# Bias products of a 16-layer modulated convolution network: one product with the sum of three taps in place of three products

### Which function is being tuned?

```python
def _layer(x, style, w, b, mw, mb, typ):
    s = style @ mw.T + mb
    weight = SCALE * w * s[:, None, :, None]
    demod = lax.rsqrt(jnp.sum(weight * weight, axis=(2, 3)) + EPS)
    weight = weight * demod[:, :, None, None]
    if typ == 'same':
        out = jax.vmap(_conv_same)(x, weight) + b[None, :, None]
    elif typ == 'upsample':
        out = jax.vmap(_conv_up)(x, weight.transpose(0, 2, 1, 3)) + b[None, :, None]
        out = _blur(out, 2.0 * blur_k, (1, 1))
    elif typ == 'downsample':
        xb = _blur(x, blur_k, (2, 2))
        out = jax.vmap(_conv_down)(xb, weight) + b[None, :, None]
    return out
...
for i, typ in enumerate(('same', 'upsample', 'same', 'downsample')):
    out = _layer(out, style, weights[i], biases[i], mod_w[i], mod_b[i], typ)
...
x = x + _L0_cond_ref(x, cond_512, ...)   # and the same for L1, L2, L3
```

### Which lines change?

A new buffer `wts` holds, for the three layers that the bias steps use, the sum of the three taps. GpSimd fills it once per block with two additions of 64 partitions by 3 x 64 elements, at n = 4 for the first block and at step 21 of the 64 for the next ones. TensorE multiplies by it once where it multiplied three times and accumulated. It waits for `wts` in `BIAS_U`; GpSimd waits for the previous block's `BIAS_S` before it writes `wts` again.

```diff
+TAP_SUMS, FIRST_TAP_SUMS = 21, 4
...
+        wts = sb("wts", [C, 3, C])
...
                 elif stage == BIAS_U:
                     pe.wait_ge(s["bv1"], k + 1)
-                    for t in range(K):
-                        m = pe.matmul(fl[0:C, 0:NB], wT[:, k, LT[2], t, :], bv[:, 0, :],
-                                      start=(t == 0), stop=(t == K - 1), skip_group_check=True)
+                    pe.wait_ge(s["wts"], k + 1)
+                    m = pe.matmul(fl[0:C, 0:NB], wts[:, LT[2], :], bv[:, 0, :], start=True, stop=True, skip_group_check=True)
                     if k >= 1:
-                        for t in range(K):
-                            m = twice(NB, NB, wT[:, k, LT[0], t, :], bv[:, 2, :], t == 0, t == K - 1)
+                        m = twice(NB, NB, wts[:, LT[0], :], bv[:, 2, :])
                     m.then_inc(s["bp1"], 1)
                 elif stage == BIAS_S:
                     pe.wait_ge(s["bv2"], k + 1)
-                    for t in range(K):
-                        m = twice(512, NB, wT[:, k, LT[3], t, :], bv[:, 1, :], t == 0, t == K - 1)
+                    m = twice(512, NB, wts[:, LT[3], :], bv[:, 1, :])
                     m.then_inc(s["bp2"], 1)
...
+            def tap_sums(k):
+
+                if k == 0:
+                    pool.wait_ge(s["wa2"], 16)
+                    pool.wait_ge(s["wa"], 16)
+                else:
+                    pool.wait_ge(s_taps[k], 16)
+                    pool.wait_ge(s["bp2"], k)
+                link(pool.tensor_tensor(wts[:, :, :], wT[:, k, :, 0, :], wT[:, k, :, 1, :], ALU.add))
+                sig(pool.tensor_tensor(wts[:, :, :], wts[:, :, :], wT[:, k, :, 2, :], ALU.add), "wts")
...
                 for k, i in build_at(n):
                     build(k, i)
+                if n == FIRST_TAP_SUMS:
+                    tap_sums(0)
+                if n % NB == TAP_SUMS and n // NB + 1 < NBLK:
+                    tap_sums(n // NB + 1)
```

More of the change, by code:

```diff
@@ L186, in build @@
             "w2hi", "w0hi", "wl", "w2l", "w0l", "rp", "rf", "rhi", "rl", "rt", "rdd", "S0", "wsq", "w1t", "w2f", "wa2", "wa", "coef", "w0f", "wb", "w3rest",
-            "ws", "Sp", "sq", "Dp", "var", "rcp", "var0", "sqrt", "e2", "warm",
+            "ws", "wts", "Sp", "sq", "Dp", "var", "rcp", "var0", "sqrt", "e2", "warm",
             "Sp2", "sall", "wsq2", "sq2", "Dp2", "Dp01",
```

### What did one profiled run look like?

The page is one execution under the profiler, slowest core; times in us unless marked ns, Lnnn a source line. Parts: engine busy times, 40 slices in busy tenths (PEclk is TensorE's granted clock), DMA queues, the critical chain, the costliest instruction groups (busy, mean ns, idle before and its releaser), DMA issues.

```text
span 1373.3 us, 20164 instructions
## 1 busy us (share of the span) xinstructions
PE 1367.1 (100%) x7117; PEld 1147.8 (84%) x7117; DVE 1024.5 (75%) x1593; ACT 720.7 (52%) x1206; POOL 327.7 (24%) x591
## 2 busy tenths in 40 slices
PE   9999999999999999999999999999999999999999
PEld 7888888888888888888888888888888888888887
DVE  8878977767676896776777789677677676776775
ACT  6554544545445454454554455545546466566564
POOL 3101054231322111321122111141112331222210
PEclk9999999999999999999999999999999999999999
DMA  7333133331333313333223231233332064123311
GB/s 260 119 108 108 55 111 116 119 109 52 110 108 108 107 48 116 116 112 115 80 82 115 101 115 58 105 108 126 109 115 86 0 155 137 61 102 115 115 48 69
DMA packets 75362, 140.82 MB, mean 103 GB/s; under 512 B 6720, under 2 KB 8896, under 8 KB 75264
## 3 DMA queue, kind: packets, MB, share of 16 engines
q1 hardware_dynamic: 74896, 139.26, 29.9%
q10 hardware_dynamic: 368, 0.28, 0.1%
HBM read 71.94 MB, written 67.24 MB: 101 GB/s over the span
## 4 chain that ended last, share of the span: by engine, by line
PE 99%; DVE 1%; ACT 0%; issue 0%; DVEq 0%; ACTq 0%
PE ps L440 96%; PE ps L368 1%; PE ps L574 1%; PE ps L583 0%; PE ps L564 0%; PE ps L592 0%; PE ps L420 0%; PE ps L393 0%; DVE xl L927 0%; DVE scr L833 0%; DVE vf L966 0%; DVE w3q L1030 0%; ACT w3h L720 0%; DVE scr L1077 0%; DVE X L955 0%
## 5 line engine op out<-in xcount | busy, mean ns | idle before, releaser
L707 ACT ACTIVATE zh<-ps,t_bx 128x512 fp32r<-128x512 f32 x256 | 176.4, 689 | 600.6 <-PE ps L440 598.4
L440 PE MATMUL ps<-zh,gh 128*128 128x512 f32 (+1 forms) x1028 | 409.2, 398 | 0.0
L440 PE MATMUL ps<-zl,gh 128*128 128x512 f32 (+1 forms) x1028 | 404.9, 394 | 0.0
L440 PE MATMUL ps<-zh,gl 128*128 128x512 f32 (+1 forms) x1028 | 281.9, 395 | 0.0
L933 DVE SCALAR_TENSOR_TENSOR zl<-ps,t_bx,zh 128x512 fp32r<-128x512 f32 x256 | 190.5, 744 | 80.3 <-ACT zh L707 80.3
L440 PEld LDWEIGHTS ps<-zh,gh 128*128 128x128 f32 x1028 | 193.6, 188 | 44.8 <-DVE zl L933 0.4
L440 PEld LDWEIGHTS ps<-zh,gl 128*128 128x128 f32 x1028 | 193.5, 188 | 44.8
L440 PEld LDWEIGHTS ps<-zl,gh 128*128 128x128 f32 x1028 | 193.8, 188 | 43.7 <-issue 0.2
L942 DVE SCALAR_TENSOR_TENSOR X<-ps,t_D,X 128x511 f32<-128x511 f32 x255 | 190.1, 745 | 47.3 <-PE ps L440 47.0
L927 DVE SCALAR_TENSOR_TENSOR xl<-X,t_S,xh 128x513 fp32r<-128x513 f32 x256 | 197.4, 771 | 8.3 <-ACT xh L695 6.0
L1198 POOL TENSOR_TENSOR w3h<-w3q,w3h 64x256 fp32r<-64x256 f32 x63 | 49.6, 787 | 641.4 <-ACT w3h L720 639.6
(11 more groups left out here) (189 smaller groups left out, 1865.4 us busy)
## 6 DMA issues: line engine op xcount, KB each, us to landing
out_x<-X SPq DMA_DIRECT2D x255, 256.5 KB, 2.9
X<-out_x SPq DMA_DIRECT2D x96, 513.0 KB, 6.7
X<-x_in SPq DMA_DIRECT2D x32, 513.0 KB, 6.5
pk<-taps_in SPq DMA_DIRECT2D x3, 512.0 KB, 12.5
pk<-pack_in SPq DMA_DIRECT2D x3, 352.0 KB, 12.6
pk<-sets_in SPq DMA_DIRECT2D x4, 128.0 KB, 2.0
xe<-ends_in SPq DMA_DIRECT2D x1, 256.0 KB, 11.5
pk<-taps_in SPq DMA_DIRECT2D x2, 96.0 KB, 3.7
```

The costliest lines, as they stand in the source:

```text
L440: return pe.matmul(out_ap, a, b, start=first, stop=last, skip_group_check=True)
L707: act.activation(zh[n % 2][:, ZPAD:ZPAD + M], ps[:, ZP + n % 2, :], IDENT, bias=tab["bx"][:, k, b:b + 1]).then_inc(s["zhi"], 1)
```

### What were the times without the change?

| | |
|---|---|
| median of 3 runs | 1375.31 us (1375.26 to 1377.36) |
| profiled execution, own time | 1375.15 us |
| its span | 1373.3 us |
| TensorE matmul (PE) | 1367.1 us busy, 100% of the span, x7117 |
| TensorE weight load (PEld) | 1147.8 us, 84% |
| VectorE (DVE) | 1024.5 us, 75% |
| ScalarE (ACT) | 720.7 us, 52% |
| GpSimd (POOL) | 327.7 us, 24%, x591 |
| granted TensorE clock | 1.0 |

### Faster or slower?

New time over old: 0.9983, so close to no change.

| | before | after |
|---|---|---|
| median | 1375.30 us (1374.79 to 1377.36, 12 runs) | 1372.86 us (1371.93 to 1374.85, 12 runs) |
| ratio | | 0.9983, 95% interval 0.9975 to 0.9991 |
| profiled execution | 1375.15 us | 1372.23 us |
| its span | 1373.3 us | 1370.4 us |
| TensorE matmul | 1367.1 us, x7117 | 1364.3 us, x7045 |

The kernel became 2.4 us faster, 0.17% by the ratio, where 3.3 us were forecast. The count of matmul records fell by 7117 - 7045 = 72, and there are eight more GpSimd instructions.

What follows compares the result with a forecast made beforehand. The prediction took TensorE to bound the kernel from end to end: 72 removed records give 1.8 + 0.25 + 1.3, summed as 3.4 us, less 0.1 us for waits, so 1372.0 us, 3.3 us (0.24%) less, range 1371.0 to 1373.6.

Steps and rivals of the forecast that it cites:

- TensorE's stream sets the end, so what leaves it leaves the time: Whole kernel: the chain that ended last lies 99% on TensorE, so removed time leaves the total about one for one.
- a gain of more than 0.2%: Whole kernel: a time below 1372.6 us, chance 0.64; within 0.2% had 0.34, slower 0.02.
- GpSimd's additions and the added wait cost next to nothing: Eight GpSimd additions, each below 0.74 us, done over 20 us before need, never reach the chain; TensorE's wait is already met.
- The 0.1 us that the prediction left for the four waits: TensorE's one more semaphore wait in each BIAS_U, already met and priced by no row: 0.1 us for the four.
- The price of a removed record: 72 records priced by distance between starts, 42 to 60 ns each in BIAS_U and BIAS_S: 3.4 us in sum.
- the gaps between large and small products stay: On TensorE, the gaps where it goes from large to small products and back were to stay; no size given.
- the even price: BIAS_U and BIAS_S: 42 to 46 or near 60 ns for every record, taken from the distance between starts.
- The prediction's own way to the other side: TensorE bias steps: drain, refill and the wait keep back half the gain, 1373.6 us; within 0.2% had chance 0.34.

### Why was the prediction nearly right, and a quarter of its saving did not come?

**That TensorE's stream sets the end, so what leaves it leaves the time: right.** The change removes 72 short fp32 matmul records from TensorE. The bias stretches of the trace became shorter by 0.23 us (first `BIAS_U`), 3 x 0.46 us (the later ones) and 4 x 0.24 us (`BIAS_S`), 2.57 us in all. The median fell by 2.44 us (ratio 0.9983, 0.9975 to 0.9991, so by 1.2 to 3.4 us). Between the first and the last `BIAS_S` the kernel lost 770.76 - 768.66 = 2.10 us, and the stretches in between lost the same 2.10 us: one for one. This is the main cause of the outcome. The prediction gave 0.64 to a gain of more than 0.2%, and 0.17% came; the interval, 0.09% to 0.25%, reaches to both sides of that bound.

**That GpSimd's additions and the added wait cost next to nothing: right.** With both added to the kernel before and the products left as they were, the time was 1375.39 us against 1375.26 us (ratio 1.0, 0.9991 to 1.0009), and the 770.76 us were unchanged to the last digit. With both taken from the kernel after, and one tap's products in place of the sum's, the 768.66 us were unchanged too. The 0.1 us that the prediction left for the four waits is seen in neither. Small misses lie inside: the additions were to take under 0.74 us each and under 1.5 us for a block, and they took up to 0.78 us, and 0.71 + 0.87 us in the first block. They end 16 us ahead of need in the first block and 21 us in the others, so it makes no difference.

**The price of a removed record: the step that failed.** The prediction divided a stretch by its records, 0.50 us by 12, and took 42 ns off for each of eight removed, 0.33 us for a `BIAS_S`; it took 0.6 us for a later `BIAS_U`. Measured were 0.24 and 0.46 us. That is the whole of the excess: 3.4 us were summed, 2.57 us came. The prediction said that the gaps between large and small products stay, but the 0.50 us that it divided by 12 run up to the start of the large product and so contain one. The average holds a fixed part, and the fixed part does not leave with the records. With 4, 12 and 48 records `BIAS_S` took 0.26, 0.50 and 1.54 us, which is 0.14 us and 29 to 30 ns a record. The first `BIAS_U` has only unpaired products (written to one half of the PSUM partitions) and lost 0.23 us with 4 records, 58 ns each, where the prediction had 60. A later `BIAS_U` lost 0.23 us more with 8 paired ones (the same product for either half in turn), 29 ns each, where the prediction had 45. With every bias product made four times the kernel took 1387.20 us, 11.9 us more; the line with its fixed part gives 11.7 us, the even price 15.2 us.

The prediction's own way to the other side was close to this: the few records left pay for drain and refill, the extra wait delays the issue, and half of the gain is kept back. About a quarter was, all of it in the fixed part and none in the wait.

**What the fixed part and the two prices are.** All stretches fit 0.14 us + 58 ns for each step, where a step holds one record, or two if they write different halves of the PSUM partitions. A later `BIAS_U` of before is 6 steps of one and 6 of two: 0.14 + 12 x 0.058 = 0.84 us, as measured; after it is 2 and 2, 0.14 + 4 x 0.058 = 0.37, measured 0.38. When the halves of the paired products were put one after the other, `BIAS_S` rose from 0.50 to 0.66 us with the same twelve records.

In the last `BIAS_S` of the kernel before, the pairs of records start at 846.12, 846.23 and then every 0.06 us up to 846.47, and the large product starts at 846.62. So the fixed part lies in the first gap, 0.11 us, and in the last, 0.15 us, each longer than a step. Around the stretch there is more that stays: the last large record starts 0.33 us before the first small one, and the second large record 0.34 us after the first, before and after the change alike, where large ones otherwise follow in 0.23 us.

"TensorEngine Tiling (Array Packing)" of the Trainium skill, section Tiling Modes, says that tiles operate independently, so that different ones can load weights and multiply in parallel. The traces agree with 30 against 58 ns. The same section says that a change of the tiling mode drains the engine. The records do change from 128*128 to 64*64 and back, and the traces show the 0.14 us within the stretch, but not that it is the mode and not some other part of the transition. "TensorE: Matmul & The Clock Gate" of the Trainium skill, section LDWEIGHTS (loading the stationary operand), has a weight load last its columns divided by 1.2 in ns; for 64 columns that is an estimate of 53 ns. Here the weight load records of these products last 129 to 135 ns each and follow in steps of 58 ns, so no single one shows the 53 ns. No run varied the columns, so whether the step is the weight load's stays open.

### What carries over to other kernels?

Take the price of removing a part of a burst from two sizes of the burst, not from its average: what is fixed for entering and leaving it (0.14 us of 0.50 here) stays as long as one product of the burst is left. Small products like these, 64 x 64 weights by 64 columns in fp32, that write different halves of the PSUM partitions should take turns; then a pair costs the step of one (0.50 us in turns, 0.66 us half by half, for twelve records). Where the effect is 0.2% and the times of one kernel spread by as much, compare the distance between two landmarks of the trace: here it agreed to 0.01 us between kernels that do the same on TensorE.

### What did the runs show of the hardware that was not expected?

In the kernel before with only the order of its paired products changed, the three taps of the lower half first and the three of the upper half behind them, the twelve records of `BIAS_S` still began in pairs in three of nine steps; a strict order by halves would have had twelve single steps and 0.84 us instead of 0.66. The starts can be split into two series of six with the same spacing, the second begun 0.17 us after the first (0.50 + 0.17 us are about the 0.66 measured). That reads as if products of the second half began beside those of the first, but the records do not name their half, so it is argued and not shown.

The start of an execution can differ by about 2 us, as much as the effect studied. In three of the six traces TensorE waited 1.1 to 1.2 us for ScalarE's `w3h` between 8 and 10 us, and its granted clock was 0.50, the 1.2 GHz level, in the stretch from 12 to 13 us. Two of them (the kernel after with one tap in place of the sum, and the kernel before with the halves one after the other) were back at 1.00 by 15 us, and their first `BIAS_U` began at 62.92; the third (the kernel before with the additions and the wait added) was at 0.50 until 18 us and began it at 64.54. The other three kept 1.00 and began it at 62.22 to 62.87 us. These are traces of different kernels, so it is likely and not shown that this is a source of the spread of 1374.5 to 1377.4 us between the runs of the kernel before.
